# Constants loaded ahead of the bias, the first bias product moved, one product marked as a transposition, two waits of weight loads dropped

## The diff under test

The loads of the identity and the carry are issued ahead of the three bias rows. The first bias product becomes a step of its own and stands ahead of the first transposition. Of the warm products around the first projection, three stood ahead of it and seven behind it; now one stands ahead and nine behind. All warm steps are written as steps of one product, each with its own waits; their number is unchanged. The product with the identity in oT is marked as a transposition. The loads of pieces 6 and 7 of the last stage no longer wait for the products of the blocks whose slot they take (`SPLIT_DOWN[1][0]` is 8, `PIECE` and `SLOTS` are 3), only for the split.

```diff
     'pe': [
-        ('warm', 8, 7, 0), ('zT', 0), ('warm', 2, 7, 0), ('warm', 1, 7, 0), ('qkv', 0), ('warm', 7, 7, 0), ('zT', 1),
+        ('warm', 1, 7, 0), (seven more), ('bias',), ('zT', 0), ('warm', 1, 7, 0), ('qkv', 0), ('warm', 1, 7, 0), (eight more), ('zT', 1),
...
-        ('BT',), ('result', 0, 1), ('warm', 2, 5, 2), ('B', 0, 0), ('B', 0, 1), ('warm', 3, 5, 2), ('warm', 16, 5, 2),
+        ('BT',), ('result', 0, 1), ('warm', 1, 5, 2) twice, ('B', 0, 0), ('B', 0, 1), ('warm', 1, 5, 2) nineteen times,
...
-        ('warm', 1, 4, 3), ('out', 0), ('out', 1), ('warm', 7, 4, 3), ('warm', 7, 4, 3), ('warm', 7, 4, 3),
-        ('prep', 1, 0, 0), ('prep', 1, 1, 0), ('warm', 2, 4, 3), ('warm', 2, 4, 3), ('prep', 1, 0, 1),
+        ('warm', 1, 4, 3), ('out', 0), ('out', 1), ('warm', 1, 4, 3) twenty-one times,
+        ('prep', 1, 0, 0), ('prep', 1, 1, 0), ('warm', 1, 4, 3) four times, ('prep', 1, 0, 1),
...
             tokens(0)
             tokens(1)
+            consts(0)
             sp.wait_ge(dve_const, 1)
             for row in BIAS_ROWS:
                 sp.dma_start(bias[row:row + 1, :], A["bias"]).then_inc(s_bias, 16)
-            consts(0)
             consts(1)
...
                     sp.wait_ge(F[1]["low_weights_ready"], PIECE * (c - SLOTS + 1))
-                    sp.wait_ge(F[1]["block_added"], PIECE * (c - SLOTS + 1))
+                    if PIECE * (c - SLOTS) < SPLIT_DOWN[1][0]:
+                        sp.wait_ge(F[1]["block_added"], PIECE * (c - SLOTS + 1))
                 piece(1, c)
...
                 pe.wait_ge(ATT["o_ready"], i + 1)
-                mm(o, ao[:, q, :], ident[:, :], start=(i == 0), stop=True).then_inc(ATT["o_transposed"], 1)
+                mm(o, ao[:, q, :], ident[:, :], start=(i == 0), stop=True, is_transpose=True).then_inc(ATT["o_transposed"], 1)
...
                 if i == 0:
-                    add_first_bias(bank(qkv_bank(i), 3 * P), 3 * P)
                     const_wait(pe, 1)
...
+            def first_bias():
+                add_first_bias(bank(qkv_bank(0), 3 * P), 3 * P)
+
+            steps = {"warm": warm, "bias": first_bias, "zT": transpose_input, ...
```

More of the change, by code:

```diff
@@ L186 @@
     'pe': [
-        ('warm', 8, 7, 0), ('zT', 0), ('warm', 2, 7, 0), ('warm', 1, 7, 0), ('qkv', 0), ('warm', 7, 7, 0), ('zT', 1),
+        ('warm', 1, 7, 0), ('warm', 1, 7, 0), ('warm', 1, 7, 0), ('warm', 1, 7, 0), ('warm', 1, 7, 0), ('warm', 1, 7, 0), ('warm', 1, 7, 0), ('warm', 1, 7, 0), ('bias',), ('zT', 0), ('warm', 1, 7, 0), ('qkv', 0), ('warm', 1, 7, 0), ('warm', 1, 7, 0), ('warm', 1, 7, 0), ('warm', 1, 7, 0), ('warm', 1, 7, 0), ('warm', 1, 7, 0), ('warm', 1, 7, 0), ('warm', 1, 7, 0), ('warm', 1, 7, 0), ('zT', 1),
         ('state', 0), ('qT', 0), ('qkv', 1), ('zT', 2), ('sums', 0), ('qkv', 2), ('zT', 3), ('qT', 1), ('sums', 1),
@@ L205 @@
         ('down', 0, 1, 5), ('row', 0, 1, 7), ('sprep', 0, 7), ('down', 0, 1, 6), ('down', 0, 1, 7), ('down', 0, 1, 8),
-        ('BT',), ('result', 0, 1), ('warm', 2, 5, 2), ('B', 0, 0), ('B', 0, 1), ('warm', 3, 5, 2), ('warm', 16, 5, 2),
+        ('BT',), ('result', 0, 1), ('warm', 1, 5, 2), ('warm', 1, 5, 2), ('B', 0, 0), ('B', 0, 1), ('warm', 1, 5, 2), ('warm', 1, 5, 2), ('warm', 1, 5, 2), ('warm', 1, 5, 2), ('warm', 1, 5, 2), ('warm', 1, 5, 2), ('warm', 1, 5, 2), ('warm', 1, 5, 2), ('warm', 1, 5, 2), ('warm', 1, 5, 2), ('warm', 1, 5, 2), ('warm', 1, 5, 2), ('warm', 1, 5, 2), ('warm', 1, 5, 2), ('warm', 1, 5, 2), ('warm', 1, 5, 2), ('warm', 1, 5, 2), ('warm', 1, 5, 2), ('warm', 1, 5, 2),
         ('dxT', 0), ('dxT', 1), ('spread', 2), ('B', 0, 3), ('sprep', 1, 1), ('sprep', 1, 3), ('B', 0, 4),
@@ L215 @@
         ('add', 12), ('C', 15), ('add', 14), ('add', 13), ('add', 15), ('residual', 1), ('residual', 0),
-        ('warm', 1, 4, 3), ('out', 0), ('out', 1), ('warm', 7, 4, 3), ('warm', 7, 4, 3), ('warm', 7, 4, 3),
-        ('prep', 1, 0, 0), ('prep', 1, 1, 0), ('warm', 2, 4, 3), ('warm', 2, 4, 3), ('prep', 1, 0, 1),
+        ('warm', 1, 4, 3), ('out', 0), ('out', 1), ('warm', 1, 4, 3), ('warm', 1, 4, 3), ('warm', 1, 4, 3), ('warm', 1, 4, 3), ('warm', 1, 4, 3), ('warm', 1, 4, 3), ('warm', 1, 4, 3), ('warm', 1, 4, 3), ('warm', 1, 4, 3), ('warm', 1, 4, 3), ('warm', 1, 4, 3), ('warm', 1, 4, 3), ('warm', 1, 4, 3), ('warm', 1, 4, 3), ('warm', 1, 4, 3), ('warm', 1, 4, 3), ('warm', 1, 4, 3), ('warm', 1, 4, 3), ('warm', 1, 4, 3), ('warm', 1, 4, 3), ('warm', 1, 4, 3),
+        ('prep', 1, 0, 0), ('prep', 1, 1, 0), ('warm', 1, 4, 3), ('warm', 1, 4, 3), ('warm', 1, 4, 3), ('warm', 1, 4, 3), ('prep', 1, 0, 1),
         ('prep', 1, 1, 1), ('block', 1, 1, 0), ('block', 1, 1, 1), ('block', 1, 1, 2), ('block', 1, 1, 3),
@@ L1818, in add_residual @@
                    ys(SSM, 1)[:, n[0]:n[-1] + 1, :].rearrange("p t d -> p (t d)"), start=True, stop=False)
-            steps = {"warm": warm, "zT": transpose_input, "qkv": project, "qT": transpose_query, "sums": running_sums, "state": state,
+            def first_bias():
+                add_first_bias(bank(qkv_bank(0), 3 * P), 3 * P)
+            steps = {"warm": warm, "bias": first_bias, "zT": transpose_input, "qkv": project, "qT": transpose_query, "sums": running_sums, "state": state,
                      "oT": transpose_output, "y": project_output, "prep": moe_prep, "weights": transpose_weights, "row": spread_row,
```

## What the kernel has to compute

```python
# layer 0: attention, B = 4, N = 1024, E = 128, 16 heads of 8
q = elu(x @ Wq.T + bq) + 1;  k = elu(x @ Wk.T + bk) + 1;  v = x @ Wv.T + bv
kv = cumsum(k[..., :, None] * v[..., None, :], axis=tokens)
o = einsum('bhnd,bhnde->bhne', q, kv)
y = o @ Wo.T + bo
# layer 3: experts, E = 8, C = 128, H = 341, the two best per token
h1 = einsum('nc,ehc->enh', xt, w1);  h2 = einsum('nc,ehc->enh', xt, w2)
expert_out = einsum('enh,ech->enc', silu(h1) * h2, w3)
out = einsum('ne,enc->nc', route, expert_out)
```

## Where the time went without the edit

| | |
|---|---|
| median of 3 runs | 268.09 us (267.68 to 268.73) |
| profiled execution, span | 265.2 us, the slowest of 8 cores (261.0 to 265.2 us) |
| TensorE matmul busy | 234.7 us (89%) |
| VectorE busy | 205.1 us (77%) |
| ScalarE busy | 167.6 us (63%) |
| GpSimd busy | 155.8 us (59%) |
| chain that ended last | PE 56%, DVE 14%, ACT 12%, issue 8%, POOL 6%, DMA 2% |

### Profiler output for the unedited kernel

How to read it: one execution, slowest core, us unless ns; L and a number is a source line. 1 busy time by engine, 2 the same in 40 slices (tenths; PEclk the granted TensorE clock), 3 DMA queues, 4 the chain that set the end, 5 groups by cost and what they waited for, 6 DMA issues and landing times.

```text
span 265.2 us, 3456 instructions; the slowest of 8 cores (261.0 to 265.2 us)
## 1 busy us (share of the span) xinstructions
PE 234.7 (89%) x912; PEld 140.7 (53%) x912; DVE 205.1 (77%) x458; ACT 167.6 (63%) x362; POOL 155.8 (59%) x155
## 2 busy tenths in 40 slices
PE   6989979989999999889785876778998999999991
PEld 2346646765577544555562433344464765677750
DVE  4548797996988769778889999998977766545654
ACT  3266449655564476889999687665746444757632
POOL 4376658241115002578468999999942003899992
PEclk9999999999999999999997699979999999999997
DMA  4980000000000001600000000000000002333101
GB/s 104 254 235 3 2 2 1 0 2 1 0 0 0 1 2 24 244 2 0 0 0 0 4 1 0 0 0 0 0 2 1 0 1 89 91 90 89 30 0 40
DMA packets 6472, 8.74 MB, mean 33 GB/s; under 512 B 2163, under 2 KB 5043, under 8 KB 6454
## 3 DMA queue, kind: packets, MB, share of 16 engines
q1 hardware_dynamic: 6454, 8.53, 11.2%
HBM read 8.27 MB, written 0.26 MB: 32 GB/s over the span
## 4 chain that ended last, share of the span: by engine, by line
PE 56%; DVE 14%; ACT 12%; issue 8%; POOL 6%; DMA 2%; SPq 1%; POOLq 0%; DVEq 0%; ACTq 0%
PE PS L1626 8%; DVE mh L1408 7%; PE PS L1541 7%; PE PS L1545 6%; PE PS L1542 6%; PE PS L1735 6%; ACT mpow L997 4%; PE PS L1476 4%; POOL routed_parts L732 3%; PE PS L1603 2%; DVE mP L1419 2%; PE PS L1465 2%; ACT L756 2%; POOL akv L651 1%; PE PS L1523 1%
## 5 line engine op out<-in xcount | busy, mean ns | idle before, releaser
L1408 DVE TENSOR_TENSOR_SCAN mh<-PS,entry,mdB 128x512 f32<-128x512 f32 x32 | 38.7, 1265 | 0.8 <-ACT PS L1009 0.8
L704 POOL TENSOR_TENSOR mdB<-mdx,ys 128x1024 f32<-128x1024 f32 x16 | 37.4, 2363 | 2.0 <-DVE mdx L1358 1.4
L1321 DVE TENSOR_TENSOR hidden<-PS,silu 128x512 f32<-128x512 f32 x40 | 26.9, 684 | 14.6 <-ACT silu L886 9.4
L1541 PE MATMUL PS<-z,wsplit 128*128 128x512 f32 x80 | 36.3, 454 | 0.1
L1330 DVE TENSOR_TENSOR hidden<-PS,hidden 128x512 f32<-128x512 f32 x38 | 25.6, 686 | 9.0 <-PE PS L1603 8.6
L1725 PE MATMUL PS<-mparts,pickr 128*128 128x512 f32 x42 | 21.2, 573 | 12.7 <-ACT ys L1028 4.8
L886 ACT ACTIVATE silu<-PS 128x512 f32<-128x512 f32 x40 | 22.9, 591 | 14.7 <-PE PS L1545 14.6
L1542 PE MATMUL PS<-z,wsplit 128*128 128x512 f32 x80 | 31.6, 395 | 0.0
L1545 PE MATMUL PS<-z,wsplit 128*128 128x512 f32 x80 | 31.6, 395 | 0.0
L1735 PE MATMUL PS<-mP,ident 128*128 128x512 f32 x60 | 28.1, 609 | 0.0
L1009 ACT ACTIVATE PS<-mdl,aneg 128x512 f32<-128x512 f32 x32 | 21.9, 690 | 9.7 <-DVE mh L1408 9.7
(11 more groups left out here) (207 smaller groups left out, 523.2 us busy)
## 6 DMA issues: line engine op xcount, KB each, us to landing
raw<-in_wm SPq DMA_DIRECT2D x10, 576.0 KB, 6.2
wtaps<-in_taps_wide SPq DMA_DIRECT2D x1, 512.0 KB, 4.3
X<-in_x SPq DMA_DIRECT2D x1, 256.0 KB, 5.0
out_x<-X SPq DMA_DIRECT2D x2, 128.0 KB, 1.9
X<-in_x SPq DMA_DIRECT2D x1, 192.0 KB, 3.8
wqkv<-in_wqkv SPq DMA_DIRECT2D x1, 192.0 KB, 2.8
raw<-in_wm SPq DMA_DIRECT2D x1, 192.0 KB, 2.4
wskip<-in_wskip SPq DMA_DIRECT2D x1, 128.0 KB, 5.8
```

Source lines behind the costliest of these rows:

```text
L704: pool.tensor_tensor(mdB[:, kk % 3], mdx[:, 1], mBs[n % 2].rearrange("p (o t) -> p o t", o=1).to_broadcast([P, 2, GW]), ALU.mult).then_inc ...
L1321: dve.tensor_tensor(buf["hidden"][:, kk % HIDDEN, :], bank(M_UP[kk % 2]), buf["silu"][:, kk % 2, :], ALU.mult)\
L1408: dve.tensor_tensor_scan(mh[:, n % 3, h, :], bank(S_DEC[h]), mdB[:, kk % 3, h, :], entry[:, h, n:n + 1], ALU.mult, ALU.add).then_inc(MAM[" ...
L1541: mm(dst, w[0], x[:, 0], start=start, stop=False)
```

## Measured

The kernel needs nearly the same time, 0.43% more.

The changed kernel took 268.99 us in the median of 20 runs, the kernel before 268.02 us in 20 runs beside it; the ratio is 1.0043, with a 95% interval of 1.0022 to 1.0064. It became slower by about 1.2 us (0.0043 of 268.02). Runs in which the cores of one die ran at a much lower clock are left out of all ratios, and such dies out of all averages over dies.

The account below looks back on a forecast made before the run. Limits: loads and TensorE at the start, nearly always busy TensorE at the output transpositions, GpSimd at the end. Gains 0.3 + 0.6 + 0.26 = 1.2 us, cut to 1.0 for later waits: 268.1 to 267.1 us, range 265.9 to 268.6.

Parts of the forecast that it names:

- The loads, the step that failed: Last stage: with the two last loads waiting only for the low weights, the last block is there in time, gaining 0.26 us.
- The 0.26 us themselves: End of kernel: GpSimd's 0.26 us wait for ScalarE's share of the last weight block was to vanish; six low parts stay.
- The start: Opening: bias lands last, at 5.3 to 5.9 us; projection starts near 8.1 to 8.5 instead of 9.15 us; gain 0.3 us.
- The marked output transposition: Output transposition, TensorE nearly always busy: one pass, 0.11 instead of 0.22 us, eight times; at most 0.9 us, counted 0.6.
- The way to the other side: Forty-odd late warm products: repeated semaphore waits lengthen each some 0.05 us, 2 us, giving 269.1 us; slower by over 0.5%: 0.11.

## Afterwards

### Why the prediction was wrong

The main cause: the change was slower by 1.2 us (ratio 1.0043) because three weight loads of the last stage (pieces 5, 6 and 7, the last blocks' weights) went out together instead of one at a time, and met those of the neighbouring core. The first of the three, which ScalarE was already waiting for, then landed late. With only the two waits dropped, the slowest core of a die (four cores, averaged over dies) was 1.1 ± 0.6 us longer than that of the kernel before; with the rest of the change kept and the waits put back, the ratio was 0.9979 (0.9924 to 1.0034), and as good (0.9979, 0.9937 to 1.0020) with the last two loads waiting only for the first to land. With all waits kept and 768 KB of useless loads behind the same load, the ratio was 1.0064 (1.0028 to 1.0101).

- **The loads, the step that failed.** The prediction looked at what the dropped waits let come sooner: GpSimd's wait of 0.26 us for the last block. It did not ask what the earlier loads run beside. The first of the three loads (piece 5) is awaited for 1.46 to 1.63 us even before the change. In the changed kernel it was awaited 2.65 to 3.46 us on four of eight cores. GpSimd, which splits the same weights after ScalarE, then waited 1.2 to 2.0 us and was busy without a pause from there to the end of its work, so the delay reached the end; TensorE stood still for 0.9 to 1.7 us. The stretch from the last transposition of that stage's input (zm) to the end grew from 60.7 to 61.1 us to 62.0 to 63.1 us on these cores. The sign of this term was wrong: +1.1 us measured, -0.26 us counted.
- **The 0.26 us themselves.** GpSimd's wait for the last block is gone in the changed kernel, but the gain did not come either. The wait was 0.26 us on the slowest core and from nothing to 0.22 us on the others. On the four cores where piece 5 was on time, the six low parts begin 46.2 to 46.4 us after the last transposition of zm, against 46.1 to 46.4 us before, and the stretch to the end is 60.8 to 61.0 us against 60.7 to 61.1 us.
- **Why half of the cores.** Cores 0 and 1, 2 and 3, 4 and 5, 6 and 7 form pairs, and the loads of one core hold up those of its partner. The core whose three loads go out first is not held up (a wait of 1.66 to 1.83 us); its neighbour, 1.1 to 2.4 us behind, is. With gaps of 3.7 and 6.0 us neither core waited more than 1.77 us. Most of the delay lies ahead of the first packet of data: it moved 1.57 to 2.33 us after the issue on the late cores, 0.95 to 0.97 us on the others. Once it moved, the load needed 3.2 us instead of 2.8 to 3.0 us to land. The Trainium skill says in HBM Reference, section Specifications (TRN2), that the two cores of a domain share its bandwidth and that with both streaming each gets about 358 GB/s. These traces agree that the loads of a pair get in each other's way, but not evenly: of cores 1 and 0 the earlier ran up to 396 and 406 GB/s, and the later moved 161 and 244 GB/s in its first two microseconds.
- **The slowest core decides.** One colliding pair of the four is enough to lengthen the kernel. In the profiled execution of the changed kernel three of the four affected cores (0, 3 and 7) were also the three slowest, at 266.7, 266.4 and 267.0 us.
- **The start, counted at -0.3 us.** The step's own numbers give less: the projection 0.65 to 1.05 us earlier, less 0.8 us for the two warm products moved behind it, is between 0.2 us lost and 0.2 us gained. Measured alone: ratio 0.9971 (0.9921 to 1.0020), and 265.59 ± 0.50 us against 265.55 ± 0.32 us on the slowest core of a die, which leaves room for 0.3 us either way and shows neither. The projection starts earlier where the bias lands early (7.63 instead of 9.08 us on core 2), but the nine warm products behind it give most back: the second running-sum product starts 0.5 us earlier there. The bias was said to land by 5.9 us. It let its product start only at 6.47 us on core 7, and since the transposition now stands behind the bias product, that core came 0.46 us later to the second running-sum product than before (one execution each). Core 7 was the slowest of the changed kernel.
- **The marked output transposition, counted at -0.6 us.** The price was right, one record instead of two, 0.11 us each. The eight were taken to be on the chain because TensorE is busy there. From the second running-sum product (18.51 us, early in the attention stage) to the first zm transposition, which follows that stage, the kernel with the mark alone took 24.20 us against 24.30 us: 0.1 us. Four of these transpositions do stand in the chain of waits of the kernel before, so even the chain promised 0.4 us: another path was only 0.1 us shorter. Between tiles the chain goes through ScalarE's copies and GpSimd's products of 1.95 us each (GpSimd's `akv`), which the mark doesn't touch; TensorE only waits a little longer for them. The mark alone measured a ratio of 0.9994 (0.9956 to 1.0031), too wide to settle it; the stretch settles it.
- **The way to the other side.** It was put on the repeated waits of the warm products. They cost nothing: the 65 recorded warm products take 19.1 us with a mean of 447 ns, against 19.1 us and 448 ns, and TensorE's idle time ahead of them is 1.6 us both times. The kernel did end there, at 268.99 against the 269.1 us of that sentence, but by another cause.

Left open: what the pair shares, the memory or the way to it, since no run here has the two cores load from different places; and why the late core's first packet comes so late. The gaps between cores are taken from times that each core counts from its own start. Also open is whether the start and the mark together are a true gain; with the waits put back the slowest core of a die was 0.6 ± 0.4 us shorter, but the ratio's interval holds 1.

### What to carry to other kernels

A wait on a load that nobody needs yet may be what keeps it out of the way of one that is needed now. Before dropping it, look at whether the load issued just ahead is already awaited (here 1.5 us, by ScalarE), and count what the extra bytes do to its landing, with the neighbouring core's loads added. If a load should go earlier, let it wait for the urgent one's landing: that took the loss away with no other wait (ratio 0.9979, 0.9937 to 1.0020). And count a cheaper instruction neither by the busy share nor by its full price in the chain of waits: the chain names one path, and the next one may be hardly shorter (here 0.4 us in the chain, 0.1 us gained).

### What the runs showed of the hardware that was not expected

- When both cores of a pair load at nearly the same time, the later one pays, and mostly before its data moves. The first packet of its 576 KB load moved 1.57 to 2.33 us after the issue, against 0.95 to 0.97 us on the core that issued 1.1 to 2.4 us earlier. On cores 1 and 0 of the changed kernel, the earlier core ran up to 396 and 406 GB/s; the later one had 161 and 244 GB/s in its first two microseconds with its DMA engines 79 and 85% busy. The wait for a 576 KB load differed by up to 2.1 us within one pair (1.67 against 3.78 us).
- TensorE's pace at the start differs between cores of one execution, while the granted clock reads 1.00 in all of the first 14 us, on cores with either pace (core 0 before, cores 2 and 7 after). The bias product of 384 columns took 0.91 us on some cores and 1.64 us on others, before and after the change. A warm product of 512 columns took 0.43 us (the pace of 1.2 GHz) or half of that. The Trainium skill says in TensorE: Matmul & The Clock Gate, Part 1, that the change from the low to the high rate comes at another point in each run of the same kernel. The traces agree, and show it between the cores of one execution: before the change the four cores whose bias product took 0.91 us reach the first zm transposition 39.8 to 40.9 us after their start, the four whose took 1.38 or 1.64 us after 42.8 to 43.2 us. Part of that spread is still between the cores of a pair when the last stage loads (1.0 to 3.3 us before the change).
